# A third buffer for the state products, earlier stores of B and C, and new slots in an interleaved audio tower

## The edit

The scan area grows from four to five buffers of four states, three of them for products; product group g now waits for the sum of group g-3, counted on across batches (with two buffers the parity did the same). The pad in front of what shares that memory later grows with it. On the DMA queue the stores of B and C for a batch are issued before the load of the experts' weights, not behind it, and the number of the second expert is read after the first expert's transfer was issued. All tables of slots have new values.

```diff
+        READS = 3
-        scan_area = first_sb("scan_area", [P, 4, GROUP * T])
+        scan_area = first_sb("scan_area", [P, 2 + READS, GROUP * T])
-        read = [by_state(scan_area[:, 2 + i, :]) for i in range(2)]
+        read = [by_state(scan_area[:, 2 + i, :]) for i in range(READS)]
-        sb("to_c_area", [P, 352])
+        sb("to_c_area", [P, 352 + (READS - 2) * GROUP * T])
-        read_summed = signal("read_summed", NG, head=2)
+        read_summed = signal("read_summed", NG, head=READS)
-        DRIVE_AT = (23, 0, 4, 7, 7, 11, 14, 21)
-        PAIRS_AT = (5, 7, 11, 12, 12, 22, 29, 34)
-        SUM_AT = (10, 17, 20, 23, 28, 29, 35, 38)
-        GATED_AT = (21, 36)
-        PAIRS_END_AT = (5, 7, 11, 12, 12, 22, 29, 32)
-        SUM_END_AT = (10, 17, 20, 23, 28, 29, 30, 32)
+        DRIVE_AT = (30, 0, 4, 7, 8, 10, 13, 21)
+        PAIRS_AT = (4, 7, 10, 13, 13, 29, 31, 34)
+        SUM_AT = (8, 16, 22, 25, 28, 30, 35, 36)
+        GATED_AT = (21, 38)
+        PAIRS_END_AT = (6, 7, 10, 12, 12, 25, 27, 41)
+        SUM_END_AT = (11, 13, 22, 23, 24, 29, 29, 32)
-        EXPERTS_AT = dict(out=12, h1=10, mean=9, center=11, square=11, var=17, rs=13, norm=14, gate=21, top=15,
-                          exp=15, pair=18, wcol=23, weigh=21, mix=23, up0=(9, 28, 0, 13), gelu0=(8, 11, 0, 10),
-                          down0=7, add0=26, up1=(18, 11, 9, 14), gelu1=(26, 16, 10, 16), down1=29, add1=30)
+        EXPERTS_AT = dict(out=11, h1=10, mean=9, center=11, square=10, var=15, rs=13, norm=14, gate=20, top=15,
+                          exp=16, pair=18, wcol=23, weigh=21, mix=22, up0=(27, 28, 15, 27), gelu0=(10, 20, 16, 23),
+                          down0=27, add0=26, up1=(14, 8, 7, 7), gelu1=(27, 2, 16, 16), down1=29, add1=30)
...
-                            scale=15, diag=12, turn=(22, 0, 2), turned=(9, 17, 18), attn=9, add=20, mean4=23,
-                            center4=21, square4=23, var4=28, rs4=26, norm4=27, router=29, top4=30, exp4=30, prob4=0,
+                            scale=15, diag=10, turn=(23, 11, 8), turned=(0, 17, 0), attn=12, add=20, mean4=12,
+                            center4=21, square4=20, var4=25, rs4=24, norm4=27, router=29, top4=29, exp4=31, prob4=30,
...
+        def read_of(b, g):
+
+            return read[(NG * b + g) % READS]
...
-                chosen = [sp.value_load(top_i[0:1, j:j + 1], min_val=0, max_val=E - 1) for j in range(2)]
-
-                sp.sem_clear(experts_known)
-                for j, e in enumerate(chosen):
+                for j in range(2):
+                    e = sp.value_load(top_i[0:1, j:j + 1], min_val=0, max_val=E - 1)
+                    if j == 0:
+                        sp.sem_clear(experts_known)
...
-                store_b(n, i)
...
+            store_b(2, 0)
             load_experts(0)
             loads(2, 0, lambda: None)
             for n in range(2, B - 1):
+                store_b(n + 1, 1 - n % 2)
                 load_experts(n - 1)
                 loads(n + 1, 1 - n % 2, lambda: keep_rest(n - 2))
...
-                    wait(dve, read_summed, b, u // 2 - 1)
-                dve.tensor_tensor(read[u // 2 % 2][:, UNIT * (u % 2):UNIT * (u % 2 + 1), :], ring[u % 2][:, :, 0:T], c_rows[:, UNIT * states:UNIT * (states + 1), :],
+                    wait(dve, read_summed, b, u // 2 + 1 - READS)
+                dve.tensor_tensor(read_of(b, u // 2)[:, UNIT * (u % 2):UNIT * (u % 2 + 1), :], ring[u % 2][:, :, 0:T], c_rows[:, UNIT * states:UNIT * (states + 1), :],
```

More of the change, by code:

```diff
@@ L348, in audio_tower @@
         SLOTS = 2 * NU
-        DRIVE_AT = (23, 0, 4, 7, 7, 11, 14, 21)
-        PAIRS_AT = (5, 7, 11, 12, 12, 22, 29, 34)
-        SUM_AT = (10, 17, 20, 23, 28, 29, 35, 38)
-        GATED_AT = (21, 36)
-        PAIRS_END_AT = (5, 7, 11, 12, 12, 22, 29, 32)
-        SUM_END_AT = (10, 17, 20, 23, 28, 29, 30, 32)
-        GATED_END_AT = (21, 32)
-        FRONT_AT = dict(mean=2, center=0, square=0, var=5, rs=1, norm=2, xi0=6, xi1=8, silu=8, z0=11, z1=0, silu1=4,
-                        silu_z=1, bc=14, bc_copy=12, dt0=17, abs0=13, dt1=21, abs1=18, soft=0, dtu=16)
@@ L358, in audio_tower @@
-        EXPERTS_AT = dict(out=12, h1=10, mean=9, center=11, square=11, var=17, rs=13, norm=14, gate=21, top=15,
-                          exp=15, pair=18, wcol=23, weigh=21, mix=23, up0=(9, 28, 0, 13), gelu0=(8, 11, 0, 10),
-                          down0=7, add0=26, up1=(18, 11, 9, 14), gelu1=(26, 16, 10, 16), down1=29, add1=30)
-        ATTENTION_AT = dict(mean3=5, center3=0, square3=0, var3=2, rs3=1, norm3=2, q=6, q_copy=2, k=6, k_copy=5, v=7,
-                            v_copy=8, low=9, lowest=0, score=(12, 16, 19), top=(10, 12, 14), exp=(10, 13, 14),
-                            scale=15, diag=12, turn=(22, 0, 2), turned=(9, 17, 18), attn=9, add=20, mean4=23,
-                            center4=21, square4=23, var4=28, rs4=26, norm4=27, router=29, top4=30, exp4=30, prob4=0,
-                            gates=31, gates_copy=14)
@@ new lines, in audio_tower @@
+        SUM_END_AT = (11, 13, 22, 23, 24, 29, 29, 32)
+        GATED_END_AT = (21, 32)
+        FRONT_AT = dict(mean=0, center=0, square=0, var=3, rs=1, norm=2, xi0=6, xi1=0, silu=9, z0=9, z1=0, silu1=3,
+                        silu_z=2, bc=13, bc_copy=12, dt0=19, abs0=13, dt1=22, abs1=18, soft=5, dtu=13)
+        EXPERTS_AT = dict(out=11, h1=10, mean=9, center=11, square=10, var=15, rs=13, norm=14, gate=20, top=15,
+                          exp=16, pair=18, wcol=23, weigh=21, mix=22, up0=(27, 28, 15, 27), gelu0=(10, 20, 16, 23),
+                          down0=27, add0=26, up1=(14, 8, 7, 7), gelu1=(27, 2, 16, 16), down1=29, add1=30)
@@ new lines, in audio_tower @@
+        ATTENTION_AT = dict(mean3=0, center3=0, square3=0, var3=3, rs3=1, norm3=2, q=6, q_copy=2, k=4, k_copy=3, v=7,
+                            v_copy=8, low=9, lowest=6, score=(11, 12, 20), top=(10, 12, 14), exp=(10, 13, 14),
+                            scale=15, diag=10, turn=(23, 11, 8), turned=(0, 17, 0), attn=12, add=20, mean4=12,
+                            center4=21, square4=20, var4=25, rs4=24, norm4=27, router=29, top4=29, exp4=31, prob4=30,
+                            gates=31, gates_copy=27)
@@ new lines, in audio_tower @@
+        EXPERTS_END_AT = dict(out=5, h1=9, mean=7, center=5, square=12, var=13, rs=10, norm=14, gate=17, top=11,
+                              exp=18, pair=18, wcol=20, weigh=10, mix=21, up0=(20, 22, 24, 25), gelu0=(3, 22, 23, 23),
+                              down0=16, add0=22, up1=(9, 26, 23, 27), gelu1=(25, 12, 29, 10), down1=30, add1=31)
+        ATTENTION_END_AT = dict(mean3=5, center3=5, square3=7, var3=0, rs3=0, norm3=3, q=7, q_copy=8, k=10, k_copy=8,
+                                v=11, v_copy=11, low=13, lowest=4, score=(7, 3, 16), top=(11, 7, 14),
+                                exp=(12, 13, 17), scale=15, diag=17, turn=(18, 5, 19), turned=(18, 4, 19), attn=22,
+                                add=22, mean4=10, center4=3, square4=22, var4=24, rs4=24, norm4=10, router=30,
+                                top4=27, exp4=30, prob4=3, gates=31, gates_copy=28)
@@ new lines, in audio_tower @@
+        ATTENTION_LAST_AT = dict(mean3=0, center3=0, square3=1, var3=3, rs3=2, norm3=4, q=5, q_copy=6, k=7, k_copy=5,
+                                 v=5, v_copy=7, low=2, lowest=3, score=(9, 12, 16), top=(3, 11, 7), exp=(10, 14, 5),
+                                 scale=6, diag=16, turn=(17, 18, 19), turned=(0, 18, 20), attn=0, add=20, mean4=21,
+                                 center4=7, square4=21, var4=24, rs4=24, norm4=24, router=26, top4=7, exp4=29,
+                                 prob4=28, gates=30, gates_copy=30)
@@ L384, in audio_tower @@
+        CHOICE_AT = (16, 17, 12, 20, 22, 22, 23, 24, 28, 8, 31, 24, 27)
+        PARTS8_AT = (9, 13, 12, 15, 17, 8, 18, 20, 17, 24, 25, 26, 17, 31)
+        PARTS9_AT = (0, 1, 4, 6, 8, 9, 10, 13, 15, 16, 17, 18, 3, 16, 20, 22, 25, 18, 26, 29)
+        SECOND_CHOICE_AT = (0, 0, 0, 4, 1, 2, 9, 1, 7, 18, 12, 20, 7)
         EARLY_RESULTS = 1
@@ L567, in loads @@
                     load_c(n, i, g)
+            store_b(0, 0)
             loads(0, 0, lambda: None)
+            store_b(1, 1)
             loads(1, 1, lambda: None)
+            store_b(2, 0)
             load_experts(0)
@@ L703, in add_group @@
                 wait(pool, read_ready, b, 2 * g + 2)
-                r = read[g % 2]
+                r = read_of(b, g)
                 pool.tensor_tensor(r[:, 0:2, :], r[:, 0:2, :], r[:, 2:4, :], ALU.add).then_inc(pairs_added.sem, 1)
@@ L1390, in add_group @@
                 wait(pe, pairs_added, b, 2 * g + 2)
-                mm(y_bank[:, 0:T], ident[:, :], read[g % 2][:, 0, :], start=False, stop=last)\
+                mm(y_bank[:, 0:T], ident[:, :], read_of(b, g)[:, 0, :], start=False, stop=last)\
                     .then_inc(read_summed.sem, 1)
```

## What the kernel has to compute

```python
h  = tok(x)                                    # 5-tap dense conv, relu, batch norm -> (8, 371, 128)
# layer 0, mixer: a state-space model with 256 channels and 16 states per batch
xn = layernorm(layernorm(h)) * ln_g + ln_b
xi, z = split(xn @ W_in.T); xc = silu(causal_conv(xi) + conv_b)
dt_low, Bm, Cm = split(xc @ W_x.T);  dt = softplus(dt_low @ W_dt.T + b_dt)
for t in range(L):                             # one recurrence for each channel and state
    hs = exp(dt[t] * A) * hs + dt[t] * Bm[t] * xc[t]
    y[t] = sum over the 16 states of hs * Cm[t]
h = h + ((y + xc * D) * silu(z)) @ W_out.T
# layer 0, experts: two of eight chosen per batch, 128 -> 512 -> 128, gelu
h = h + sum_j w_j * (gelu(layernorm(h) @ w1[e_j] + b1[e_j]) @ w2[e_j] + b2[e_j])
h = h + attention(layernorm(h))                # layer 1, one head of 128, softmax over 371
# layer 1, experts: each of eight takes its 92 best tokens, 128 -> 256 -> 128, gelu
h = h + expert_choice(layernorm(h))
```

## Baseline

| what | value |
|---|---|
| median of 3 runs | 807.53 us (807.11 to 813.64) |
| the profiled execution's own time | 810.27 us |
| its span in the profile | 808.5 us |
| TensorE, busy | 608.1 us (75%) |
| VectorE, busy | 578.0 us (71%) |
| ScalarE, busy | 537.6 us (66%) |
| GpSimd, busy | 475.8 us (59%) |
| mean granted TensorE clock | 0.867 |

### One profiled run, no edit

How to read it: one execution, slowest core, us unless ns; L and a number is a source line. 1 busy time by engine, 2 the same in 40 slices (tenths; PEclk the granted TensorE clock), 3 DMA queues, 4 the chain that set the end, 5 groups by cost and what they waited for, 6 DMA issues and landing times. The chain is left out here.

```text
span 808.5 us, 7622 instructions
## 1 busy us (share of the span) xinstructions
PE 608.1 (75%) x2128; PEld 390.9 (48%) x2128; DVE 578.0 (71%) x990; ACT 537.6 (66%) x962; POOL 475.8 (59%) x338
## 2 busy tenths in 40 slices
PE   7646385787777877878778866866788776979998
PEld 4323142344444444444444433432565666878897
DVE  2348889788798689689889789992442455338986
ACT  2266366766867767767967765543866858586675
POOL 0069987967777857777877768624232333543333
PEclk9768577997998899899999797785889988989999
DMA  5062613503501620530630630130100000000000
GB/s 146 0 250 94 226 38 144 210 3 121 207 38 59 227 82 30 213 124 0 244 124 0 236 133 0 53 114 9 53 0 10 13 1 8 10 21 11 9 13 20
DMA packets 17608, 66.58 MB, mean 82 GB/s; under 512 B 2822, under 2 KB 6430, under 8 KB 17502
## 3 DMA queue, kind: packets, MB, share of 16 engines
q1 hardware_dynamic: 17278, 65.87, 23.1%
q10 hardware_dynamic: 288, 0.23, 0.1%
HBM read 62.38 MB, written 2.18 MB: 80 GB/s over the span
## 5 line engine op out<-in xcount | busy, mean ns | idle before, releaser
L1082 DVE TENSOR_TENSOR_SCAN psum<-psum,scan_area 128x371 f32<-128x371 f32 x256 | 223.8, 919 | 42.0 <-POOL scan_area L684 19.4
L696 POOL TENSOR_TENSOR scan_area<-carried,b_area 128x1484 f32<-128x1484 f32 x63 | 193.3, 3072 | 58.0 <-DVE psum L1082 57.8
L835 ACT ACTIVATE psum<-carried,neg_a 128x371 f32<-128x371 f32 x256 | 135.0, 564 | 59.0 <-DVE scan_area L1064 58.7
L1064 DVE TENSOR_TENSOR scan_area<-psum,c_area 128x742 f32<-128x742 f32 x128 | 118.5, 926 | 21.4 <-PE psum L1391 19.8
L705 POOL TENSOR_TENSOR scan_area<-scan_area 128x742 f32<-128x742 f32 x64 | 96.1, 1502 | 52.9 <-DVE scan_area L1064 52.9
L1256 DVE TENSOR_TENSOR hid_g<-hid,psum 128x742 f32<-128x742 f32 x64 | 59.3, 927 | 87.6 <-ACT hid L950 50.4
L1533 PE MATMUL psum<-x_parts,weights_hi 128*128 128x372 f32 x256 | 88.6, 382 | 7.2 <-ACT gates_hl L938 4.3
L950 ACT ACTIVATE hid<-psum,vecs 128x371 f32<-128x371 f32 x128 | 66.1, 568 | 39.1 <-PE psum L1533 38.7
L1391 PE MATMUL psum<-scan_area,ident 128*128 128x371 f32 x128 | 61.5, 567 | 25.1 <-POOL scan_area L707 25.0
L1443 PE MATMUL psum<-xn,expert 128*128 128x371 f32 x128 | 55.5, 536 | 25.9 <-ACT hid L879 11.5
L707 POOL TENSOR_TENSOR scan_area<-scan_area 128x371 f32<-128x371 f32 x64 | 62.3, 973 | 5.0
(11 more groups left out here) (225 smaller groups left out, 1247.9 us busy)
## 6 DMA issues: line engine op xcount, KB each, us to landing
b_area<-b_dram SPq DMA_DIRECT2D x32, 742.0 KB, 5.7
c_area<-c_dram SPq DMA_DIRECT2D x32, 742.0 KB, 4.4
expert<-moe SPq DMA_DIRECT2D x16, 514.5 KB, 4.0
weights_raw<-moe_w SPq DMA_DIRECT2D x4, 512.0 KB, 5.8
x_area<-xn SPq DMA_DIRECT2D x8, 185.5 KB, 6.0
out<-out_sb SPq DMA_DIRECT2D x8, 185.5 KB, 1.9
x_area<-x_t SPq DMA_DIRECT2D x1, 562.5 KB, 6.1
x_area<-x_t SPq DMA_DIRECT2D x1, 561.0 KB, 8.2
```

The lines of the kernel that those rows point to most:

```text
L696: pool.tensor_tensor(drive[g % 2], dtu[i][:, half:half + 1, :].to_broadcast([P, GROUP, T]), b_rows[:, GROUP * states:GROUP * (states + 1), ...
L835: act.activation(ring[u % 2][:, k, 0:T], dt[i][:, half, :], ACT.Exp, scale=neg_a[:, at:at + 1])\
L1064: dve.tensor_tensor(read[u // 2 % 2][:, UNIT * (u % 2):UNIT * (u % 2 + 1), :], ring[u % 2][:, :, 0:T], c_rows[:, UNIT * states:UNIT * (sta ...
L1082: ins = dve.tensor_tensor_scan(h, h, drive[u // 2 % 2][:, UNIT * (u % 2) + k, :], 0.0, ALU.mult, ALU.add)
```

## Expected

VectorE was taken to set the pace during the scans, busy 47.8 of 60 us, its idle time the time to win. The sum was 807.5 - 13 - 2 - 3 = 789.5 us, between 774 and 803 us.

## On the chip

The kernel now needs 3.2% less time.

The changed kernel took 783.44 us (median of 4 runs, 781.66 to 783.87) against 808.4 us before (4 runs): the ratio is 0.9681, with a 95% interval of 0.9639 to 0.9722. The ratios in this text are taken from all runs of both kernels, and can differ by some 0.2% from the quotient of the two medians. The profiled execution took 783.35 us with a span of 781.6 us, where the span before was 808.5 us. The span is 26.9 us shorter.

A forecast was written before the change was run, and what follows sets the result against it.

The forecast's parts named there:

- three gains in the sum: 13 us from the third buffer, 2 us from slots within scan turns, some 3 us from slots behind the scans.
- A third buffer takes away the wait of the product for a sum two groups back: During the scans, VectorE's 19.8 us in 19 waits for sums should all go, with 13 us counted as gained.
- The new slots of the steady turns give 2 us.: Within scan turns, main pieces nearly keep their order; 2 us counted for the decays and the attention product.
- New slots behind the scans give some 3 us.: Behind the scans, VectorE is busy 31.2 of 60 us, one wait for V is 6.1 us; gain some 3 us.
- The last layer's remaining 200 us keep their order.: At the kernel's end, the last layer's remaining 200 us or so keep their order; no gain was counted.
- The way to the other side: Next batch's first drive waits up to 3.9 us each turn, adding about 27 us; near 817 us; slower chance 0.09.
- The earlier stores of B and C: Stores ahead of the experts' weights touch no wait shown; VectorE lost only 4.6 us to drives; no gain counted.

## Looking back

### Why the prediction was right in its number and wrong in its cause

The forecast was 789.5 us, between 774 and 803; 783.44 us was measured. That the time fell into the range was luck: of the three gains in the sum two (15 us together) were not there at the end of the kernel, and the third was some eight times as large as counted. The main cause of the 25 us is the new order of experts, attention, choice of tokens and last-layer parts in the turns around and behind the last scan. (A turn is the work woven around one batch's scan, a part is one expert of the last layer for one batch, and tables of slots give the order.) The tables of that stretch alone brought the kernel before to 785.42 us, ratio 0.9683, against 0.9681 for the whole change.

- **"A third buffer takes away the wait of the product for a sum two groups back (19.8 us), and 13 us of it reach the end."** This is the step that failed. The wait did vanish, but nothing measurable reached the end: with the third buffer alone the kernel took 808.91 us, ratio 1.0004 (0.9972 to 1.0036). The scan's wait for its decays, which ScalarE makes, rose from 17.6 to 31.4 us. The prediction had said that such waits would take over, and then still credited two thirds. The decays go through a ring of two: ScalarE may write those of a unit only when VectorE has made the product of two units back, and in the changed kernel ScalarE still sat 41.1 us waiting for products (58.7 us before), all turns taken together. So the two engines wait for each other around that ring, which the change left as it was; that the ring is what limits is read from the code and these waits, not tried.
- **"The new slots of the steady turns give 2 us."** The eighth turn, the last with a scan, began at 469.2 us in the changed kernel and at 475.0 to 480.7 us in the five profiles with the old buffers and steady slots (477.6 us in the kernel before), so some 8 us were gained in seven turns. They were lost again in the eighth turn, which took 68.0 us instead of 59.9 to the end of its scans. With the new tables of the last turns but the old buffer and steady slots it took 61.9 us, so most of that loss came with the buffer and the steady slots themselves, VectorE waiting 4.2 us for decays there where it had waited 0.3. With the old tables of the last turns behind the new steady ones the kernel took 814.46 us, ratio 1.0054. At the end the scans' part of the change is worth nothing that was measured.
- **"New slots behind the scans give some 3 us."** This is the term that was mis-sized: from the last scan to the last gates it was 182.3 us before and 156.8 us after, so 25.5 us. The prediction took VectorE's idle time in 60 us of it and named a single wait, 6.1 us for V. In the same view, 530 to 640 us of the trace before, the gating of parts had waited 22.6 us for the gate row (a part's gates, which TensorE spreads over the partitions) and 18.8 us for the gelu. Over the whole way from last scan to last gates these were 28.5 and 41.0 us, and 4.7 and 17.6 us after the change.
- **"The last layer's remaining 200 us keep their order."** Only the last 88 us do (88.5 and 87.5 us). Before them, half of the layer's parts stand between steps of the last batches, and their places are what the tables set.
- **The way to the other side was a late first drive for the next batch (near 817 us), since its slot went from 23 to 30.** It did not come: VectorE waited 1.3 us for drives from 60 to 520 us, 4.6 us before. Nor could the new slot bring it by itself, for in GpSimd's queue the drive had not moved: the sixth pair sum, behind which it stands, went from slot 22 to 29, and the last two still come after it. A drive ahead of a pair sum did do harm where new steady slots were mixed with old last ones (814.46 us): there a drive 3.5 us late in GpSimd's queue held a pair sum, that held TensorE for 8.41 us with a score behind it, and VectorE waited 8.6 us for the score.
- **The earlier stores of B and C** were counted as nothing. They weren't tried alone; the kernel without them, with the new tables of the last turns, had the whole gain.

How the order makes time: each engine works its queue in the order in which it was written. The Trainium skill states this in "PSUM — Partial Sum Buffer", section "Engine vs sequencer instructions": the queues of ScalarE, VectorE and GpSimd are strictly first in, first out. The waits of the mixed kernel just named agree. A part passes TensorE, ScalarE, VectorE and TensorE again; where a step of another chain stands between, each engine's queue waits in turn for the others'. One such place in the kernel before, all engines (start us, us; idle before and who ended it in brackets):

```profile
609.52 2.74 PE L1450 MATMUL psum<-hid,expert 128*128 128x371 f32 x8 [0.75 <-ACT hid L879]
...
614.14 0.33 PE L1549 MATMUL psum<-gates_hl,pick_gate 128*128 128x372 f32 x1
...
614.57 0.93 DVE L1256 TENSOR_TENSOR hid_g<-hid,psum 128x742 f32<-128x742 f32 x1 [6.02 <-PE psum L1549]
...
615.41 0.53 DVE L1199 TENSOR_TENSOR xn<-a_centered,psum 128x371 f32<-128x371 f32 x1
615.86 0.60 DVE L1139 SCALAR_TENSOR_TENSOR h<-psum,w_col,h 128x371 f32<-128x371 f32 x1
...
616.61 0.86 PE L1443 MATMUL psum<-xn,expert 128*128 128x371 f32 x2 [2.13 <-DVE h L1139]
```

The gate row of a part (L1549) stands in TensorE's queue behind matmuls of an expert (L1450). VectorE has the gating of that part (L1256) ahead of the sum of that expert (L1139), so it idles 6.02 us, though the expert's matmuls were done at 612.26; and then TensorE waits 2.13 us for this sum before the next expert matmul (L1443). That all 25.5 us arise in this way is argued from the totals above and not counted place by place.

It takes several tables together to help, though which of them is not shown to the last, as the attention's or the choice's slots alone were not run. With the new places of the parts in the very last turn alone the kernel took 813.05 us (1.0025), with the attention's new slots too 802.82 us (0.9921), with those of the choice of tokens too 795.46 us (0.9832), and with all new tables of the last turns 785.42 us (0.9683). The way from the last scan to the last gates shortened with them, from 185.6 to 174.7, 169.7 and 157.0 us.

Two rivals of that account:

- **Table loads of ScalarE.** Ordering gelus and exponentials into longer runs also saves them: the changed kernel has 7 fewer ScalarE instructions (962 to 955 on the page), all of them table loads of 1,283 ns, so 9.0 us of ScalarE's time. They don't order the results: the kernels of 813.05, 802.82 and 795.46 us have 960 ScalarE instructions each. What the last five loads bring, which went with the other tables (795.46 to 785.42 us), is not separated. The Trainium skill ("ScalarE: Activation LUTs", section "What ACT_TABLE_LOAD costs") gives 1,283 ns for the load, as measured here, and a drain of 1,380 ns beside it; an estimate by it would make 7 loads 18.6 us. The trace shows no such drain: in the changed kernel an ACTIVATE began at 580.78 for 0.49 us, the load at 581.29 for 1.28 us and the next ACTIVATE at 582.58.
- **TensorE's clock.** Its mean granted clock from last scan to last gates was 0.84 before and 0.91 after, a mixture of the levels of 2.4 and 1.2 GHz; by estimate that is some 58 us at the lower level before and 28 us after (twice the missing share of the length). Its busy time for the same matmuls fell from 135.7 to 127.3 us, so 8.4 of the 25.5 us are busy time and 17.1 us are idle time. In these rows the length goes with the order and hardly with the clock: with the old order the third stretch took 79.2 us at 0.86 (third buffer alone) and 79.0 us at 0.90 (kernel before), with the new one 64.4 us at 0.93 (tables of the last turns alone) and 63.9 us at 0.97 (changed kernel). How much of the 8.4 us the end would have seen at an unchanged clock stays open. The same holds for the step from 802.82 to 795.46 us: from last scan to last gates, 4.2 of its 5.0 us are TensorE's busy time (136.7 to 132.5 us, at a clock of 0.84 and 0.87).

### What to carry to other kernels

A wait that ends last in a loop of waits is worth only the distance to the next one: before crediting a buffer, look for what the freed engine meets next. Here a second wait of the same size (17.6 us for decays beside 19.8 us for sums) was the sign that little would be left. Read a kernel's beginning, its steady part and its end, where the last batches run out, apart, and look for the largest waits in each: here 69.5 us of waits at one instruction in the 182 us behind the scans outweighed everything in 485 us of scans. Orders of several chains woven into in-order queues work as one object: a part of a good set of tables can be worth nothing (ratio 1.0025 here), and an old half beside a new one less than nothing (1.0054), so they are to be tried whole. And before a slot's new number is read as a move, write out the queue of its engine: a piece moves only if it passes another one.

### What the runs showed of the hardware

- The eighth turn of five kernels with the same buffers and steady slots began anywhere from 475.0 to 480.7 us in their profiles. So a difference of some six microseconds between two single traces needs timed runs before it is believed, and the 8.4 us gained in seven turns is not far above that.
- A switch of ScalarE's table cost the 1,283 ns of the load and some 30 ns of idle time around it (18 before and 12 behind it, the medians in the kernels before and after). Behind the last scan there were 28 loads before the change and 21 after it, some 36 and 27 us of ScalarE's time.
